# Second attention: where the next image's projections stand in the slots, and statistics an image ahead

## The chip, the cores and the metric

The kernel runs on one core of one Trainium2 chip. The metric is device time in microseconds, median of the runs. The core's engines each work through a queue of their own in order: TensorE (PE), VectorE (DVE), ScalarE (ACT), GpSimd (POOL), and SyncE (SP), which here only issues transfers. They wait for one another through semaphores.

## What is computed

Two transformer blocks follow one another on 8 images of 16 x 16 tokens with 192 channels, in float32. The first has windowed attention (12 heads of 16, windows of 14) and an MLP; the second, which the change touches, has attention over all 256 tokens of an image, 12 heads of 48, with relative positions in two directions:

```
xn = layernorm(x)
q, k, v = xn @ wq + bq, xn @ wk + bk, xn @ wv + bv        # 12 heads of 48
logits = q k^T / sqrt(48) + bias_h + bias_w               # bias from q and relative tables
out = softmax(logits) v;   x2 = x + out @ wo + bo
return x2 + gelu(layernorm(x2) @ w1 + b1) @ w2 + b2
```

## The kernel before

Four stages run one after the other: attention 0, MLP 0, attention 1, MLP 1. x stays on the chip for all 8 images. The change is in attention 1 (`Attention1`, line 1251, derived from `Attention`).

An image takes 12 slots there, one per head u. The softmax of a head is spread over slots as a software pipeline: in slot u, TensorE computes the scores of head u+3 (`pe_scores`, line 670; two matmuls over 80 rows, products recorded on L1270) and transposes the probabilities of head u (`pe_probsT`, L1277); in every second slot it multiplies by the values for two heads (`pe_values`, L1297). VectorE normalises head u+1 (`dve_norm`, L701 and L704) and takes the maximum of head u+3 (`dve_max`, L683); ScalarE takes the exponential of head u+2 (`act_exp`, L693). The transposed probabilities are copied out (`pt_out`, L723) by ScalarE, but by VectorE in slots 3, 7 and 11; ScalarE copies the attention output (`act_ao`, L1305). In slot 1 TensorE runs the output projection of the image before (`pe_back`, L1316) and VectorE adds its result to x (`dve_back`, L781). The last three score groups of an image's slots (9, 10, 11) belong already to the next image.

Beside that, the next image's front is woven into the slots. Its steps are: statistics (`dve_stats`, L404 and L408), reciprocal root on GpSimd (`pool_rstd`, L416 and L418), normalised x (`dve_xhat`, L432), transposes of it (`pe_transpose_x`, L1348), scale and shift with a split in high and low parts (`act_xn`, L1327; `dve_xn`, L1336 and L227/L228), six pairs of query and key projections (`pe_qk`, L1356; ten matmuls a pair, queries to one bank, keys to another), their copies (`act_q`, L1366; `dve_k`, L1374), the products with the relative tables (`pe_rel`, L1412), their copies (`act_rel`, L1431; `dve_rel`, L1439), and two pieces of values (`pe_v`, L1382; `act_v`, L1393; `dve_v`, L1399). Queries, keys and relative rows are scattered into the operands of the scores by DMA: SyncE issues dense rows (L1450, L1454) and half of the relative ones, GpSimd the other half (L1470, `scatter_rel`); `pool_front` waits for all copies of the relative products. A bank of a pair is free again when its copy is done (`g_free`, line 726).

The order of all this is written by hand. `run` (line 786) calls for each slot first `pe_slot`, `act_slot` or `dve_slot`, and then what `pe_fronts`, `act_fronts` and `dve_fronts` (lines 1505 to 1513) list for that slot, for the next image. In the kernel before the pairs stand three, two and one at the ends of slots 3, 4 and 5, the relative products at the end of slot 5, the values at the ends of slots 7 and 8; the statistics of the next image at the end of slot 0, `xhat` inside slot 1 ahead of the add, the transposes inside slot 2 behind the probabilities' transposition, `dve_xn` at the end of slot 2. Image 0's own front runs ahead of the loop (`started` leaves out what MLP 0 has done for it). GpSimd (`run_pool`, line 887) does for each next image the root and then the scatters, then the bias sum (`pool_xbias`, L774).

Of the kernel before, what the change touches and what calls it, by code (L numbers as in the profile page):

```python
# [40 lines left out]
B, H, W, C = 8, 16, 16, 192  # L41
# [57 lines left out]
def image_loop(eng, step):  # L99

    step(Img(0, 0), False, True)
    step(Img(0, 1), True, True)
    for pair in range(1, B // 2 - 1):
        step(Img(pair, 0), True, True)
        step(Img(pair, 1), True, True)
    step(Img(B // 2 - 1, 0), True, True)
    step(Img(B // 2 - 1, 1), True, False)


def each(step, indices):  # L110

    return [lambda eng, n, k=k: step(eng, n, k) for k in indices]
# [13 lines left out]
def build(nc, a, out):  # L126
    with ExitStack() as ctx:
# [512 lines left out]
        class Attention:  # L640
# [145 lines left out]
            def run(self, eng, which, meanwhile=None, between={}, started=False, before_v=None, following=None):  # L786

                fronts = {"pe": self.pe_fronts, "act": self.act_fronts, "dve": self.dve_fronts}[which]
                slot = {"pe": self.pe_slot, "act": self.act_slot, "dve": self.dve_slot}[which]
                for k in sorted(fronts):
                    if started and k <= 2:
                        continue
                    if before_v and k == self.V_SLOT:
                        before_v(eng)
                    for f in fronts[k]:  # L800
                        f(eng, Img(0, 0))
                    if k in between:
                        between[k](eng)
                if meanwhile:
                    meanwhile(eng)
                if which == "pe":
                    for u in range(3):
                        self.pe_scores(eng, Img(0, 0), u)
                elif which == "act":
                    for u in range(2):  # L810
                        self.act_exp(eng, Img(0, 0), u)
                else:
                    for u in range(3):
                        self.dve_max(eng, Img(0, 0), u)
                    self.dve_norm(eng, Img(0, 0), 0)

                def step(n, has_prev, has_next):
                    def ahead(u, k):

                        if u + k < self.NU:  # L820
                            return n, u + k
                        return (n.next(), u + k - self.NU) if has_next else None
                    for u in range(self.NU):
                        slot(eng, n, u, has_prev, ahead)
                        if not has_next:
                            for part in {"pe": {5: ("transpose",)}, "act": {6: ("xn",)},
                                         "dve": {3: ("stats",), 4: ("xhat",), 6: ("xn",)}}[which].get(u, ()):
                                following(eng, part)
                        if has_next:
                            for f in fronts.get(u, ()):  # L830
                                if f not in (self.pe_transpose_x, self.dve_xhat, self.act_xn):
                                    f(eng, n.next())
                    if not has_next:
                        last = len(self.pv_after) - 1
                        if which == "pe":
                            self.pe_values(eng, n, last)
                            self.pe_back(eng, n)
                        elif which == "act":
                            self.act_ao(eng, n, last)
                        else:  # L840
                            self.dve_ao(eng, n, last)
                            self.dve_back(eng, n)
                image_loop(eng, step)

            def groups_at(self, n, u, has_prev):
# [6 lines left out]
            def pe_slot(self, eng, n, u, has_prev, ahead):  # L852
                if ahead(u, 3):
                    self.pe_scores(eng, *ahead(u, 3))
                self.pe_probsT(eng, n, u)
                if u == 2 and ahead(self.NU - 1, 1):
                    self.pe_transpose_x(eng, n.next())
                for m, g in self.groups_at(n, u, has_prev):
                    self.pe_values(eng, m, g)
                if u == self.VALUES_BEHIND and has_prev:  # L860
                    self.pe_back(eng, n.prev())

            def act_slot(self, eng, n, u, has_prev, ahead):
# [44 lines left out]


        class Attention0(Attention):  # L910
            G_USES = (6, 5)
            G_OUTS = (6, 5)
            V_SLOT = 10
            VALUES_BEHIND = 1
# [316 lines left out]
                gather(QR0[p], Q0[p], self.gath)  # L1231

            def setup(self):
                self.qd, self.kd = dense[:, 0:2, :], dense[:, 2:4, :]
                self.reld = [dense[0:GH0 * WS, 4 + 2 * i:6 + 2 * i, :] for i in range(2)]
                self.scat = [sem(f"a0_scatter{i}") for i in range(3)]
                self.relscat = [sem(f"a0_relscat{i}") for i in range(3)]
                self.gath = sem("a0_gather")
                self.xmain = [sem("a0_xm0"), sem("a0_xm1")]
                self.xgath = sem("a0_xgather")  # L1240
                self.pe_fronts = {2: [self.pe_transpose_x], 3: each(self.pe_qk, (0,)), 4: each(self.pe_qk, (1,)),
                                  6: each(self.pe_rel, (1,)), 7: each(self.pe_rel, (0,)), 10: [self.pe_v]}
                self.act_fronts = {2: [self.act_xn], 3: each(self.act_q, (0,)), 4: each(self.act_q, (1,)),
                                   7: [self.act_rel], 10: [self.act_v]}
                self.dve_fronts = {0: [self.dve_stats], 1: [self.dve_xhat], 2: [self.dve_xn], 3: each(self.dve_k, (0,)),
                                   4: each(self.dve_k, (1,)), 6: [self.dve_rel], 10: [self.dve_v]}
# [2 lines left out]


        class Attention1(Attention):
            G_USES = (10, 10)
            G_OUTS = (11, 11)
            V_SLOT = 7
            VALUES_BEHIND = 1

            def pt_engine(self, u):
# [241 lines left out]
            def setup(self):  # L1499
                self.qd, self.kd, self.reld = dense[:, 0:NPAIR, :], dense[:, NPAIR:, :], rel_dense[:]  # L1500
                self.scat, self.relscat = sem("a1_scatter"), sem("a1_relscat")
                self.relscat_w = sem("a1_relscat_w")
                self.x_whole = [sem("a1_x0"), sem("a1_x1")]
                self.xl = sem("a1_xl")
                self.pe_fronts = {2: [self.pe_transpose_x], 3: each(self.pe_qk, (0, 1, 2)), 4: each(self.pe_qk, (3, 4)),
                                  5: each(self.pe_qk, (5,)) + [self.pe_rel], 7: each(self.pe_v, (0,)),
                                  8: each(self.pe_v, (1,))}
                self.act_fronts = {2: [self.act_xn], 3: each(self.act_q, (0, 1, 2)), 4: each(self.act_q, (3, 4)),
                                   5: each(self.act_q, (5,)), 6: [self.act_rel], 7: each(self.act_v, (0,)),
                                   8: each(self.act_v, (1,))}  # L1510
                self.dve_fronts = {0: [self.dve_stats], 1: [self.dve_xhat], 2: [self.dve_xn], 3: each(self.dve_k, (0, 1, 2)),
                                   4: each(self.dve_k, (3, 4)), 5: each(self.dve_k, (5,)), 6: [self.dve_rel],
                                   7: each(self.dve_v, (0,)), 8: each(self.dve_v, (1,))}

        a0 = Attention0(0, lambda n: (ld_x0 if n.index0() else ld_x, 16), xdone[0], L0_UNITS, {6 * q + 5: [q] for q in range(3)})
        m0 = Mlp(0, ACT.Gelu, xdone[0], xdone[1], False)
# [2 lines left out]
        m1 = Mlp(1, ACT.Gelu_apprx_tanh, xdone[2], xdone[3], True)  # L1519
# [130 lines left out]
        def _(pool):  # L1650
# [31 lines left out]
            a1.run_pool(pool, following=lambda e: m1.norm.pool_rstd(e, Img(0, 0)), started=True,  # L1682
                        after_front=lambda e: m1.low_weights(e, nc.gpsimd))
            stage_start(pool, 3)
            m1.run_pool(pool)
# [132 lines left out]
```

## Time and profile before

| | us |
|---|---|
| median of 3 runs | 871.84 |
| lowest, highest | 869.4, 873.34 |
| the profiled execution | 873.07 |
| its span on the core | 871.2 |
| TensorE busy in the span | 768.9 (88%) |
| VectorE busy | 534.5 (61%) |
| ScalarE busy | 436.6 (50%) |
| GpSimd busy | 128.0 (15%) |

The second attention reaches from about 437 to 775 us of the span. A row of the timeline gives start, duration, engine, line and operation, output and inputs, and, in brackets, how long the engine stood idle before it and what it waited for. Matmuls are pipelined, so a row's duration is longer than the distance to the next one.

### The profile page before, as it was taken

To read this page: it belongs to the slowest core of one execution; us is meant where nothing else is said; L and a number is where in the kernel's file an instruction comes from. 1 tells how busy PE (TensorE), PEld (TensorE's weight loads), DVE (VectorE), ACT (ScalarE), POOL (GpSimd) and SP (SyncE) were. 2 spreads that over 40 slices of the span, in tenths; PEclk is the share of its full clock that TensorE was granted. 3 is DMA by queue.
4 is the path that set the end of the run, shared out by engine and by line. 5 is a ranking of instruction groups with operands and counts; after the bars stand their busy time and mean duration, and the time that the engine had idled before them with its cause. 6 is when DMAs were issued, how large, how long until landed. Compare 5 with 4: busy or idle time off the path is not lost.

```text
span 871.2 us, 18544 instructions
## 1 busy us (share of the span) xinstructions
PE 768.9 (88%) x6570; PEld 616.6 (71%) x6570; DVE 534.5 (61%) x1592; ACT 436.6 (50%) x1421; POOL 128.0 (15%) x243
## 2 busy tenths in 40 slices
PE   3679889898998977779979999999999999997998
PEld 2556657575675644678866887878787878766887
DVE  6156777757677677465425576756666666674552
ACT  2035565656556555444434555555556555554432
POOL 7200111101111010141330101010101010101111
PEclk9999999989999997799996999999999999999999
DMA  7312621010210100100040404040404040400001
GB/s 145 70 35 35 156 35 23 14 31 6 37 20 17 26 11 1 37 1 1 2 72 1 75 1 74 2 74 1 74 1 75 1 75 2 75 0 1 20 20 36
DMA packets 39147, 30.06 MB, mean 34 GB/s; under 512 B 12662, under 2 KB 37010, under 8 KB 39056
## 3 DMA queue, kind: packets, MB, share of 16 engines
q1 hardware_dynamic: 36030, 26.55, 16.2%
q0 software_dynamic: 2048, 1.89, 1.2%
q8 instruction: 54, 0.88, 0.4%
q10 hardware_dynamic: 978, 0.43, 0.3%
q14 instruction: 37, 0.30, 0.1%
HBM read 8.77 MB, written 1.57 MB: 12 GB/s over the span
## 4 chain that ended last, share of the span: by engine, by line
PE 71%; DVE 16%; issue 4%; ACT 3%; DMA 2%; POOL 2%; SPq 1%; ACTq 1%; DVEq 0%; POOLq 0%
PE bank L1270 10%; PE bank L526 7%; PE bank L1356 7%; PE bank L1297 5%; PE bank L1145 5%; PE bank L1277 4%; PE bank L976 4%; PE bank L952 4%; PE bank L1316 4%; PE bank L1077 3%; PE bank L1412 3%; DVE Pb L704 3%; DVE xhat L432 2%; PE bank L1003 2%; PE bank L506 2%
## 5 line engine op out<-in xcount | busy, mean ns | idle before, releaser
L693 ACT ACTIVATE Pb<-bank,nmax 128x256 f32<-128x256 f32 (+1 forms) x432 | 192.4, 453 | 90.0 <-DVE nmax L683 87.2
L683 DVE TENSOR_REDUCE nmax<-bank 128x2 f32<-128x392 f32 (+2 forms) x240 | 138.7, 579 | 45.7 <-PE bank L1270 34.0
L704 DVE TENSOR_SCALAR Pb<-Pb,rsum 128x196 f32<-128x196 f32 (+2 forms) x432 | 136.2, 353 | 8.5
L723 ACT COPY area<-bank 98x392 f32<-98x392 f32 (+1 forms) x144 | 77.5, 539 | 84.3 <-PE bank L1277 72.8
L1270 PE MATMUL bank<-QK 80*128 80x256 f32 x384 | 108.2, 407 | 10.6 <-DMA QK<-rel_dense 7.9
L1270 PEld LDWEIGHTS bank<-QK 80*128 80x128 f32 x384 | 69.2, 198 | 32.1 <-issue 16.5
L693 ACT ACTIVATION_READ_ACCUMULATOR Pb<-bank,nmax 128x1 f32 x432 | 87.4, 202 | 0.0
L976 PE MATMUL bank<-ident,Pb 128*98 128x128 f32 x384 | 63.4, 290 | 20.0 <-DVE Pb L704 19.9
L515 ACT ACTIVATE area<-bank,fc1b 128x256 f32<-128x256 f32 x96 | 45.2, 476 | 58.8 <-PE bank L506 51.3
L526 PE MATMUL bank<-fc2w,area 128*128 128x192 f32 x384 | 66.4, 332 | 0.0
L976 PEld LDWEIGHTS bank<-ident,Pb 128*98 128x98 f32 x384 | 41.2, 132 | 34.3 <-DVE Pb L704 29.1
L723 DVE COPY area<-bank 60x128 f32<-60x128 f32 (+2 forms) x96 | 43.3, 451 | 34.2 <-PE bank L979 18.1
L526 PEld LDWEIGHTS bank<-fc2w,area 128*128 128x128 f32 x384 | 63.8, 194 | 0.0
L1277 PE MATMUL bank<-ident,Pb 128*128 128x128 f32 x384 | 59.5, 278 | 1.5 <-DVE Pb L704 1.5
L1277 PEld LDWEIGHTS bank<-ident,Pb 128*128 128x128 f32 x384 | 48.9, 143 | 13.0 <-DVE Pb L704 3.1
L432 DVE TENSOR_SCALAR xhat<-x_all,lnag,lnrs 128x128 f32<-128x128 f32 (+1 forms) x112 | 41.9, 432 | 23.0 <-POOL lnrs L418 22.6
L1297 PE MATMUL bank<-area 128*64 128x256 f32 x384 | 52.8, 396 | 1.3 <-DVE area L723 0.8
L416 POOL TENSOR_SCALAR lnve<-lnag 128x2 f32<-128x2 f32 x32 | 7.8, 242 | 301.5 <-DVE lnag L408 299.4
L506 PE MATMUL bank<-xnT_low,fc_high 128*128 128x256 f32 x192 | 51.3, 288 | 0.0
L952 PE MATMUL bank<-QK 64*128 64x196 f32 x384 | 47.8, 370 | 2.1 <-ACT Pb L693 1.4
L1374 DVE TENSOR_SCALAR dense<-bank,kb 96x256 f32<-96x256 f32 x48 | 23.0, 479 | 43.1 <-PE bank L1356 43.1
L1470 POOL DMA_DIRECT2D QK<-rel_dense x32 | 16.9, 534 | 196.6 <-ACT rel_dense L1431 184.5
(151 smaller groups left out, 1481.6 us busy)
## 6 DMA issues: line engine op xcount, KB each, us to landing
QK<-dense SPq DMA_DIRECT2D x32, 288.0 KB, 6.2
QK<-dense SPq DMA_DIRECT2D x48, 64.0 KB, 2.4
QK<-dense SPq DMA_DIRECT2D x90, 28.0 KB
QK<-rel_dense SPq DMA_DIRECT2D x32, 48.0 KB, 3.3
QK<-rel_dense POOLq DMA_DIRECT2D x32, 48.0 KB, 3.0
out<-x_all SPq DMA_DIRECT2D x8, 192.0 KB, 2.0
x_all<-in_x SPq DMA_DIRECT2D x1, 1344.0 KB, 16.6
QK<-in_c_hot SPq DMA_DIRECT2D x2, 384.0 KB, 5.1
```

What stands on the lines that cost most here:

```text
L506: mm = nc.tensor.matmul(self.hbank[(n.parity * NM + m) % 4][:, 0:T], w, x, start=(i == 0), stop=(i == 4))
L526: mm = nc.tensor.matmul(ybank[:, t * C:(t + 1) * C], hT[n.parity][:, m, t * P:(t + 1) * P], fc2w[self.l][:, m, :], start=(m == 0), stop=(m ...
L683: nc.vector.tensor_reduce(nmax[0:sc.shape[0], u % 3, 0:sc.shape[1]], sc, AX.X, ALU.max, negate=True).then_inc(self.m_rdy, 1)
L693: nc.scalar.activation(Pb[u % 3][0:rows, t, 0:cols], sc[:, t, :], ACT.Exp, bias=nmax[0:rows, u % 3, t:t + 1], accum_out=esum[0:rows, u % 3 ...
L704: nc.vector.tensor_scalar(Pb[u % 3][0:rows, t, 0:keep], Pb[u % 3][0:rows, t, 0:keep], rsum[0:rows, u % 3, t:t + 1], None, ALU.mult).then_i ...
L723: copy(*self.pt_views(u)).then_inc(self.pt[self.pt_engine(u)], 1)
L952: mm = nc.tensor.matmul(S_BANK[(u + j) % 3][:, t * N0:(t + 1) * N0], Q0[p][rows, i, t * P:(t + 1) * P], k, start=True, stop=True)
L976: mm = nc.tensor.transpose(ptb[0:HT0, kc * T + t * P:kc * T + (t + 1) * P], pb[:, t, kc * HT0:(kc + 1) * HT0], ident[:])
L1270: mm = nc.tensor.matmul(S_BANK[u % 3][:, t * T:(t + 1) * T], Q1[p][:, u, t * P:(t + 1) * P], K1[p][:, u, :], start=True, stop=True)
L1277: mm = nc.tensor.transpose(PT_BANK[u % 2][:, kc * T + t * P:kc * T + (t + 1) * P], Pb[u % 3][:, t, kc * P:(kc + 1) * P], ident[:])
L1297: mm = nc.tensor.matmul(O_BANK[64 * j:64 * j + 64, 0:T], V1[p][:, kc, 2 * q + j, :], PT1[:, (2 * q + j) % 4, kc, :], start=(kc == 0), stop ...
L1356: mm = nc.tensor.matmul(G_BANK[b][0:CH, 0:T], w, x, start=(i == 0), stop=(i == 4))
```

## The change

In attention 1 the six pairs are spread over slots 2, 3 and 4, two to a slot: one directly behind the slot's scores, ahead of the transposition of the probabilities (a new list, `mids`), and one at the slot's end. The relative products stay at the end of slot 5, the values go to the ends of slots 6 and 7. The transposes of x go to slot 1 behind the scores, `act_xn` likewise, `dve_xhat` to the end of slot 0, and `dve_xn` to the end of slot 1. Of the key copies (VectorE) those of the first pair of a slot stand at the slot's end, those of the second in the next slot behind the normalisation. The copies of the relative products go to slot 6 ahead of the copies of the probabilities. The statistics are done two images before they are needed by the scores, in slot 10 of the image before the one that uses them, and GpSimd takes the root behind the bias sum. Attention 0 keeps its order.

```
-                for k in sorted(fronts):
-                    if started and k <= 2:
-                        continue
+                mids = {"pe": self.pe_mids, "act": self.act_mids, "dve": self.dve_mids}[which]
+                begun = (self.pe_transpose_x, self.act_xn, self.dve_xn, self.dve_stats, self.dve_xhat) if started else ()
+                if which == "dve" and self.STATS_SLOT is not None:
+                    self.dve_stats(eng, Img(0, 1))
+                for k in sorted({*fronts, *mids}):
...
         class Attention1(Attention):
+            STATS_SLOT = 10
...
+                self.in_slot = ()
+                self.pe_mids = {1: [self.pe_transpose_x], **{2 + i: each(self.pe_qk, (2 * i,)) for i in range(3)}}
+                self.pe_fronts = {**{2 + i: each(self.pe_qk, (2 * i + 1,)) for i in range(3)}, 5: [self.pe_rel],
+                                  6: each(self.pe_v, (0,)), 7: each(self.pe_v, (1,))}
+                self.act_mids = {1: [self.act_xn], **{2 + i: each(self.act_q, (2 * i,)) for i in range(3)},
+                                 6: [self.act_rel]}
+                self.act_fronts = {**{2 + i: each(self.act_q, (2 * i + 1,)) for i in range(3)},
+                                   6: each(self.act_v, (0,)), 7: each(self.act_v, (1,))}
+                self.dve_mids = {**{3 + i: each(self.dve_k, (2 * i + 1,)) for i in range(3)}, 6: [self.dve_rel]}
+                self.dve_fronts = {0: [self.dve_xhat], 1: [self.dve_xn],
+                                   **{2 + i: each(self.dve_k, (2 * i,)) for i in range(3)},
+                                   6: each(self.dve_v, (0,)), 7: each(self.dve_v, (1,))}
+
+            def pe_slot(self, eng, n, u, has_prev, ahead):
+                if ahead(u, 3):
+                    self.pe_scores(eng, *ahead(u, 3))
+                if ahead(self.NU - 1, 1):
+                    for f in self.pe_mids.get(u, ()):
+                        f(eng, n.next())
+                self.pe_probsT(eng, n, u)
+                for m, g in self.groups_at(n, u, has_prev):
+                    self.pe_values(eng, m, g)
+                if u == self.VALUES_BEHIND and has_prev:
+                    self.pe_back(eng, n.prev())
...
+            def dve_slot(self, eng, n, u, has_prev, ahead):
+                if ahead(u, 1):
+                    self.dve_norm(eng, *ahead(u, 1))
+                if ahead(self.NU - 1, 1):
+                    for f in self.dve_mids.get(u, ()):
+                        f(eng, n.next())
+                if self.pt_engine(u) == 1:
+                    self.pt_out(eng, n, u, nc.vector.tensor_copy)
+                if ahead(u, 3):
+                    self.dve_max(eng, *ahead(u, 3))
+                if u == self.VALUES_BEHIND and has_prev:
+                    self.dve_back(eng, n.prev())
+                if u == self.STATS_SLOT and 2 * n.pair + n.par + 2 < B:
+                    self.dve_stats(eng, n.next().next())
+
+            def run_pool(self, eng, following, after_front):
+                self.norm.pool_rstd(eng, Img(0, 1))
+                self.pool_front(eng, Img(0, 0))
+                after_front(eng)
+
+                def step(n, has_prev, has_next):
+                    if has_next:
+                        self.pool_front(eng, n.next())
+                    else:
+                        following(eng)
+                    self.pool_xbias(eng, n)
+                    if 2 * n.pair + n.par + 2 < B:
+                        self.norm.pool_rstd(eng, n.next().next())
+                image_loop(eng, step)
```

ScalarE's slot is changed in the same way (`act_mids` behind the exponential, ahead of the copies).

## Rows read from the trace of the kernel before

**Rows 1.** Window of six images: length, busy PE, PEld, DVE, ACT, POOL, clock, DMA share, GB/s.

```profile
510.37:763.04 252.67, 247.56 (x2282) 202.94 (x2281) 167.74 (x443) 142.94 (x451) 24.93 (x42) 1.00 0.23 39
```

**Rows 2.** Chain of waits: start, duration, engine, output, line, instructions; a pair in slot 5.

```profile
613.23 1.19 PE bank L1356 x10
```

**Rows 3.** Timeline of TensorE at two pairs' borders, slots 3 and 5.

```profile
603.59 0.28 PE L1356 MATMUL bank<-xnT_low,wk_low 128*96 128x256 f32 x1
603.94 0.33 PE L1356 MATMUL bank<-xnH,wq_high 128*96 128x256 f32 x1
...
614.14 0.28 PE L1356 MATMUL bank<-xnT_low,wk_low 128*96 128x256 f32 x1
614.48 0.24 PE L1412 MATMUL bank<-dense,relw_h 96*32 96x48 f32 x2
```

**Rows 4.** Timeline of TensorE: scores of slot 9, first and last image.

```profile
501.19 1.10 PE L1270 MATMUL bank<-QK 80*128 80x256 f32 x4 [0.59 <-DMA QK<-rel_dense]
...
753.87 1.10 PE L1270 MATMUL bank<-QK 80*128 80x256 f32 x4 [0.38 <-ACT Pb L693]
```

**Rows 5.** Timeline behind the output projection: TensorE's next scores, then VectorE.

```profile
598.28 1.03 PE L1270 MATMUL bank<-QK 80*128 80x256 f32 x4
...
598.48 0.56 DVE L781 TENSOR_TENSOR x_all<-bank,xbias 128x384 f32<-128x384 f32 x1 [1.72 <-PE bank L1316]
598.95 0.16 DVE L701 RECIPROCAL rsum<-esum 128x2 f32<-128x2 f32 x1
...
600.28 0.54 DVE L1336 TENSOR_SCALAR xnT<-bank,lnw,lnb 128x256 f32<-128x256 f32 x1
...
601.74 0.48 DVE L228 SCALAR_TENSOR_TENSOR xnT_low<-xnH,low_rows,xnT 128x256 fp32r<-128x256 f32 x1
```

**Rows 6.** Timeline of slot 7: TensorE's transposition, then VectorE's copy and maximum.

```profile
620.84 0.60 PE L1277 MATMUL bank<-ident,Pb 128*128 128x128 f32 x4
...
621.48 0.69 DVE L723 COPY area<-bank 128x512 f32<-128x512 f32 x1 [0.36 <-PE bank L1277]
622.09 0.68 DVE L683 TENSOR_REDUCE nmax<-bank 128x2 f32<-128x512 f32 x1
```

**Rows 7.** The page's groups: busy us, mean ns, idle before; the key copies.

```profile
L1374 DVE TENSOR_SCALAR dense<-bank,kb 96x256 f32<-96x256 f32 x48 | 23.0, 479 | 43.1 <-PE bank L1356 43.1
```

**Rows 8.** Timeline of slots 11 to 1: VectorE, then TensorE's scores of slot 1.

```profile
590.76 0.69 DVE L723 COPY area<-bank 128x512 f32<-128x512 f32 x1 [1.46 <-PE bank L1277]
...
593.29 0.61 DVE L404 BATCH_NORM_STATS2 lnst<-x_all 128x6 f32<-128x192 f32 x2
...
595.65 1.11 DVE L432 TENSOR_SCALAR xhat<-x_all,lnag,lnrs 128x128 f32<-128x128 f32 x4
...
592.97 1.13 PE L1270 MATMUL bank<-QK 80*128 80x256 f32 x4
```

**Rows 9.** Timeline from the relative products' end to slot 9's scores, four engines.

```profile
617.36 1.13 PE L1270 MATMUL bank<-QK 80*128 80x256 f32 x4
...
619.14 1.13 DVE L1439 COPY rel_dense<-bank 64x384 f32<-64x384 f32 x2
...
620.26 0.97 ACT L1431 COPY rel_dense<-bank 64x384 f32<-64x384 f32 x2
...
621.85 2.11 POOL L1470 DMA_DIRECT2D QK<-rel_dense  x4 [26.24 <-ACT rel_dense L1431]
...
627.55 1.10 PE L1270 MATMUL bank<-QK 80*128 80x256 f32 x4 [0.83 <-ACT Pb L693]
```

**Rows 10.** Windows of four us in MLP 0, columns as in rows 1.

```profile
376.00:380.00 4.00, 2.25 (x20) 2.05 (x18) 2.61 (x16) 2.33 (x5) 1.77 (x3) 1.00 0.00 0
380.00:384.00 4.00, 3.28 (x20) 3.12 (x21) 2.78 (x8) 2.06 (x3) 0.59 (x2) 1.00 0.02 4
388.00:392.00 4.00, 1.53 (x12) 1.17 (x11) 2.30 (x8) 1.27 (x3) 1.88 (x3) 1.00 0.00 0
392.00:396.00 4.00, 4.00 (x18) 4.00 (x17) 1.82 (x4) 1.02 (x2) 0.00 (x0) 0.61 0.00 0
```

More of the change, by code:

```diff
@@ L794, in run @@
                 slot = {"pe": self.pe_slot, "act": self.act_slot, "dve": self.dve_slot}[which]
-                for k in sorted(fronts):
-                    if started and k <= 2:
-                        continue
+                mids = {"pe": self.pe_mids, "act": self.act_mids, "dve": self.dve_mids}[which]
[3 more added lines that the diff above has]
+                for k in sorted({*fronts, *mids}):
                     if before_v and k == self.V_SLOT:
                         before_v(eng)
-                    for f in fronts[k]:
-                        f(eng, Img(0, 0))
+                    for f in (*mids.get(k, ()), *fronts.get(k, ())):
+                        if f not in begun:
+                            f(eng, Img(0, 0))
                     if k in between:
@@ L830, in step @@
                             for f in fronts.get(u, ()):
-                                if f not in (self.pe_transpose_x, self.dve_xhat, self.act_xn):
+                                if f not in self.in_slot:
                                     f(eng, n.next())
@@ L910, in build @@
         class Attention0(Attention):
+            STATS_SLOT = None
             G_USES = (6, 5)
@@ L1233, in setup @@
             def setup(self):
+                self.pe_mids, self.act_mids, self.dve_mids = {}, {}, {}
+                self.in_slot = (self.pe_transpose_x, self.dve_xhat, self.act_xn)
                 self.qd, self.kd = dense[:, 0:2, :], dense[:, 2:4, :]
@@ L1251, in build @@
         class Attention1(Attention):
+            STATS_SLOT = 10
             G_USES = (10, 10)
             G_OUTS = (11, 11)
-            V_SLOT = 7
+            V_SLOT = 6
             VALUES_BEHIND = 1
@@ L1504, in setup @@
                 self.xl = sem("a1_xl")
[L1505 to L1510, printed above, removed]
@@ L1511, in setup @@
-                self.dve_fronts = {0: [self.dve_stats], 1: [self.dve_xhat], 2: [self.dve_xn], 3: each(self.dve_k, (0, 1, 2)),
-                                   4: each(self.dve_k, (3, 4)), 5: each(self.dve_k, (5,)), 6: [self.dve_rel],
-                                   7: each(self.dve_v, (0,)), 8: each(self.dve_v, (1,))}
+                self.in_slot = ()
+                self.pe_mids = {1: [self.pe_transpose_x], **{2 + i: each(self.pe_qk, (2 * i,)) for i in range(3)}}
+                self.pe_fronts = {**{2 + i: each(self.pe_qk, (2 * i + 1,)) for i in range(3)}, 5: [self.pe_rel],
+                                  6: each(self.pe_v, (0,)), 7: each(self.pe_v, (1,))}
@@ new lines, in act_slot @@
+            def act_slot(self, eng, n, u, has_prev, ahead):
+                if ahead(u, 2):
+                    self.act_exp(eng, *ahead(u, 2))
+                if ahead(self.NU - 1, 1):
+                    for f in self.act_mids.get(u, ()):
+                        f(eng, n.next())
+                if self.pt_engine(u) == 0:
+                    self.pt_out(eng, n, u, nc.scalar.copy)
+                for m, g in self.groups_at(n, u, has_prev):
+                    self.act_ao(eng, m, g)
+            def dve_slot(self, eng, n, u, has_prev, ahead):
+                if ahead(u, 1):
+                    self.dve_norm(eng, *ahead(u, 1))
+                if ahead(self.NU - 1, 1):
+                    for f in self.dve_mids.get(u, ()):
+                        f(eng, n.next())
+                if self.pt_engine(u) == 1:
[6 more added lines that the diff above has]
+                    self.dve_stats(eng, n.next().next())
@@ L1681, in _ @@
                 nc.gpsimd.memset(v[:, :, :, D1:64], 0.0).then_inc(prep_pool, 1)
-            a1.run_pool(pool, following=lambda e: m1.norm.pool_rstd(e, Img(0, 0)), started=True,
+            a1.run_pool(pool, following=lambda e: m1.norm.pool_rstd(e, Img(0, 0)),
                         after_front=lambda e: m1.low_weights(e, nc.gpsimd))
```

## Prediction

> **What bounds the kernel now.** I read the profile from coarse to fine. First the table of windows over six whole images of the second attention [rows 1]: TensorE is busy 247.56 of 252.67 us at a granted clock of 1.00 (its upper level, 2.4 GHz), VectorE 167.74, ScalarE 142.94. So in this stage nearly any microsecond in which TensorE stands is a microsecond of the span, and the other two have about a third of their time free. The window runs from the start of one image's output projection to the start of the projection six images on, so an image takes 252.67 / 6 = 42.11 us. Next the chain of waits: a q/k pair of ten matmuls that nothing holds up takes 1.19 us, 0.12 a matmul [rows 2]. Then TensorE's timeline, read for places where a matmul starts later than its predecessor allows. An image has four small ones among the six pairs and one larger ahead of slot 9.
>
> The small ones: two pairs follow each other directly, and the second waits until its bank is copied out. The last matmul of the first pair starts at 603.59, the next not at 603.71 but at 603.94: 0.23 late. Before the relative-position products it is 614.14 to 614.48, 0.22 late [rows 3]. The four of this image are 0.23, 0.13, 0.23 and 0.22: 0.81 us per image. A busy share doesn't show them, since a matmul's own 0.28 covers its end.
>
> The larger one: the scores of slot 9 belong to the next image and need its scattered relative rows. TensorE stands there in six of seven images, 0.59 in the first and 0.38 in the last, 0.56 on average over the seven [rows 4], plus about 0.15 hidden by the modelled end of the matmul before: I take 0.73. Together 0.81 + 0.73 = 1.54 us per image is all that the change can remove.
>
> **The change part by part.** No matmul, copy or byte is added; pieces change place in three in-order queues (TensorE, VectorE, ScalarE), and GpSimd's reciprocal root moves. What a moved piece stands behind is therefore the whole matter.
>
> *Removed, small waits.* With one pair behind a slot's scores and one at its end, a transposition or a score product of the next slot lies between any two pairs. A score group is 1.03 long and a key copy 0.48 [rows 5, 7], so those four waits go, except where the copy itself is late (B below): -0.81.
>
> *Removed, wait ahead of slot 9.* Today the products end at 617.36, VectorE copies its half at 619.14 for 1.13, ScalarE its half only at 620.26 behind a probability copy and an output copy, and GpSimd issues the scatters at 621.85; the scores start at 627.55 [rows 9]. So the last copy ends 3.87 after the products (620.26 + 0.97 - 617.36), and the scores start 6.32 after that. The change puts ScalarE's copy ahead of those two and VectorE's ahead of the maximum: the later one should end about 0.15 + 1.13 = 1.3 after the products. The rest of the way kept, the rows are there at 1.3 + 6.3 = 7.6; TensorE arrives there no sooner than today's 10.2 less the wait, 9.2 at this image (the value pieces move from slots 7 and 8 to 6 and 7 but stay inside this stretch). A margin of 1.6 us, so this wait goes: -0.73. On SyncE the relative scatters queue behind the dense ones, which wait for the last query and key copies; those come a slot's work earlier against the products than today, so the relative ones move up with GpSimd's.
>
> *Added, A: the first pair behind the output projection.* The projection is in slot 1 on TensorE, and VectorE adds its result in slot 1 too. The new order hangs the normalised input (`dve_xn`) at the end of slot 1, so behind that add; the first pair now stands in slot 2 directly behind the scores. Today the projection ends by 598.28, where scores start; the add starts 598.48 and the next operation 598.95; the four operations of `dve_xn` take from 600.28 to 601.74 + 0.48, 1.94 us [rows 5]. In the new order they'd run from 598.95 to 600.89, and with a hand-over of 0.05 (a transposition of 0.60 at 620.84 is taken up at 621.48 [rows 6]) the pair may start at 600.94. TensorE has only the scores to do meanwhile, 598.28 + 1.03 = 599.31, or 0.15 less with the drain. It stands 1.6 to 1.8; I take 1.7. Today transposes, a value product, scores and another transposition cover this. Queued behind the standing pair are slot 2's transposition and value product, and nothing on TensorE passes it. Image 0 has no projection of an image before it: A falls on images 1 to 6.
>
> *Added, B: the fourth pair in slot 3.* VectorE's slot 3 is: normalise, key copy of pair 1, copy of the transposed probabilities (unit 3 is VectorE's), maximum, key copy of pair 2. The fourth pair's key half needs the last of these. Slot 7 has the same sequence today: transposition at 620.84, copy at 621.48, maximum at 622.09 for 0.68 [rows 6]. So the key copy begins some 1.85 after the transposition starts and, with 0.48 [rows 7], ends at 2.33. TensorE wants it after its transposition (0.4 to 0.6) and the query half of five matmuls (0.6 by the 1.19 for ten), at 1.0 to 1.2. It stands 1.2 to 1.4; I take 1.35, on images 0 to 6. The copies of slots 2 and 4 have a value product of TensorE's to run beside, and no such wait.
>
> *Added, C: the transposes of x in slot 1.* They follow the scores there, and need `dve_xhat` at the end of VectorE's slot 0. VectorE reaches that end at 593.29 (there the statistics stand today), and xhat's four operations last 1.11: until 594.40. Its place there hangs on the probability copy that it takes up at 590.76, so it doesn't come sooner. The scores run from 592.97, and TensorE is through them between 593.9 and 594.1 [rows 8]. A wait of 0.3 to 0.5; 0.4, and at most 0.7 if maxima slip.
>
> *Statistics an image ahead.* 0.61 of statistics and their aggregation leave slot 0 for slot 10, where VectorE then waits for a transposition anyway (1.46 idle ahead of 590.76 [rows 8]): free. GpSimd's root no longer lies between statistics and xhat, but VectorE had other work meanwhile; nothing is gained there. Before image 0 they stand ahead of the first key copy: between 0 and 0.9, and I take 0.2, as that copy's readers come a pair later.
>
> *Sum.* Images 1 to 6: 1.7 + 1.35 + 0.4 - 1.54 = +1.91 each, 11.5. Image 0: 1.35 - 1.54 = -0.2. Start: +0.2. Total +11.5 us. The profiled execution took 873.07 (span 871.2), 1.23 above the median of the three; against it 884.6, against the median 871.84 + 11.5 = **883.3 us**.
>
> **The rivals.** *TensorE's clock falls at A.* In the four microseconds from A on TensorE would be busy for about 4 - 1.7 = 2.3. Earlier in this trace 2.25 busy of four left the clock at 1.00, while 1.53 of four was followed by a mean of 0.61 [rows 10], half clock at first, 1.2 GHz. Time at 0.61 costs 0.39 x 4 = 1.6 us; six times that is 9.4: 892.7. Against it: A's stretch is nearer the row that kept the clock. [...]
>
> *The wait ahead of slot 9 stays.* If the scatters land 1.6 us later than laid out, because SyncE's and GpSimd's issues meet the dense ones, 0.73 x 7 = 5.1 comes back: 888.4.
>
> *Not slower: TensorE makes up the time.* If the slots behind A and B are paced not by TensorE but by the chain of maximum, exponential and normalisation, that chain runs ahead while TensorE stands, and the slots after it close up. The place is slots 4 to 8; the price is A and B given back, at most 3.05. The point from which it decides is 1.91 given back per image; all of it gives (0.4 - 1.54) x 6 - 1.54 + 0.2 = -8.2, 863.6. Against it speaks the busy share [rows 1]: 98.0% leaves (252.67 - 247.56) / 6 = 0.85 us of idle per image, and the larger part of that is the wait ahead of slot 9. With half given back it is (1.91 - 1.52) x 6 - 0.87 + 0.2 = +1.7, 873.5, no change that can be told.
>
> *The change does nothing.* The waits would then just move, and A + B + C equal 1.54; it would take the k copies and the add to come in half of their measured times. I give that no chance of its own.
>
> **How the numbers follow.** The forecast as laid out: 0.72. With the ends of its terms, A 1.6 to 1.8, B 1.2 to 1.4, C 0 to 0.7 and removed 1.37 to 1.54, an image costs +1.26 to +2.53, and with image 0 and the start it is 879 to 888. Clock: 0.10 (892.7). Scatters: 0.05 (888.4). Time made up: 0.13, of it 0.06 for most (faster) and 0.07 for about half (same). The range of 8 in 10 takes in the forecast, the scatters and part of half given back, and leaves most of the clock's case out: 876 to 891. A measurement of this kernel tells some 0.5% (4.4 us) from no change: slower than 876.2 has 0.72 + 0.10 + 0.05 = 0.87, the same 0.07, faster 0.06.
>
> **What would show it.** In the profile after: the period of the projections about 44 us in place of 42.1; TensorE idle about 1.7 ahead of the first pair of an image with `xnT_low` as releaser (A), and over 1 us inside the fourth pair with the key copy L1374 as releaser (B); a short wait for xhat ahead of the transposes (C); none ahead of slot 9's scores; no 0.35 spacing between pairs; granted clock still 1.00. I am wrong if the first pair doesn't stand behind the add, if the period is under 42.5, or if the clock in the stage is below 0.95.

## The result and the profile after

The changed kernel takes 882.76 us (median of 4 runs, 879.78 to 883.45), the kernel before beside it 870.66: a ratio of 1.0128, with a 95% interval of 1.0092 to 1.0164. It is slower, by 12.1 us. The forecast was 883.3. The profiled execution of after took 882.57 (span 880.7).

The same window as in [rows 1], from the first output projection of the second attention to the seventh. Columns: length, busy PE, PEld, DVE, ACT, POOL, clock, DMA share, GB/s.

```profile
508.69:773.59 264.90, 247.32 (x2278) 203.42 (x2277) 159.58 (x437) 143.19 (x449) 23.94 (x40) 0.99 0.22 37
```

Against 252.67 the six images take 12.23 us more, while TensorE's busy time is the same (247.32 and 247.56, the slower clock of two images, below, among it), so its idle time grew from 5.1 to 17.6 us. Which waits these are, the view of waits tells for TensorE in that stretch (output, what it waited for, us in all, times, longest):

```profile
PE bank L1363 <- DVE xnT_low L228: 9.9, 6, 1.6
PE bank L1363 <- DVE dense L1381: 7.1, 6, 1.2
```

There are no others. (C does not show there: it falls among the four transposes of x, whose modelled lengths cover it.) The first line is A of the prediction, 1.64 us in each of six images, the second B, 1.19 in each (L1363 is the pair's matmul, L1356 before; L1381 the key copy, L1374 before). The wait ahead of slot 9 [rows 4] and the small ones at the pairs' borders [rows 3] are gone. The chain of waits shows how A, B and C come about. Columns: start, duration, engine, output, line, instructions; the image of 641.67, which is one of those with full clock throughout.

```profile
641.83 3.92 PE bank L1323 x24
645.77 0.06 DVE x_all L781
...
646.25 0.54 DVE xnT L1343
646.78 0.47 DVE xnH L1343
...
647.37 0.43 DVE xnT_low L227
647.79 0.41 DVE xnT_low L228
...
648.24 1.41 PE bank L1363 x10
...
653.31 1.17 PE bank L1363 x10
654.48 0.45 PE bank L1284 x4
...
654.95 0.69 DVE area L723
655.64 0.60 DVE nmax L683
656.24 0.40 DVE dense L1381
...
656.68 0.83 PE bank L1363 x5
...
682.92 0.60 DVE nmax L683
683.52 1.03 DVE xhat L432 x4
...
684.60 0.55 PE bank L1355 x3
```

A: the projection ends, VectorE adds, the four operations of `dve_xn` follow it, and only then the pair starts, 2.49 us after the projection's last matmul (648.24 - 641.83 - 3.92). In that time TensorE has one score group. B: the transposition of slot 3 is followed by copy, maximum and key copy on VectorE, and the five matmuls of the key half wait for the last. C: the transposes of x wait for xhat, which stands behind a maximum. In before the chain passes through TensorE alone, but for the small waits and the one ahead of slot 9; here VectorE stands in it three times an image.

The periods from projection to projection, in us:

| | 1 | 2 | 3 | 4 | 5 | 6 |
|---|---|---|---|---|---|---|
| before | 41.92 | 42.25 | 42.19 | 41.99 | 42.58 | 41.74 |
| after | 43.73 | **45.33** | 43.92 | 43.75 | **45.29** | 42.88 |

In periods 2 and 5 the granted clock is 0.96, in the others 1.00. The waits there are as long as in the others; the clock is a cost of its own. Windows of four us that end and begin at A's end, in image 2 and image 3:

```profile
555.00:559.00 4.00, 2.35 (x15) 1.90 (x13) 2.34 (x6) 0.00 (x0) 0.00 (x0) 1.00 0.00 0
559.00:563.00 4.00, 4.00 (x20) 3.27 (x22) 2.40 (x8) 1.06 (x2) 0.00 (x0) 0.57 0.03 6
600.32:604.32 4.00, 2.36 (x15) 1.90 (x13) 2.34 (x6) 0.00 (x0) 0.00 (x0) 1.00 0.01 4
604.32:608.32 4.00, 4.00 (x32) 3.30 (x33) 2.40 (x8) 1.76 (x4) 0.00 (x0) 1.00 0.00 0
```

The same work and the same 1.64 us wait ahead: one time the clock stands near half (1.2 GHz of 2.4) for most of the next four us and 20 instructions are done, the other time 32 at full clock.

### The profile page after: what moved, and what is told of

Read it like the earlier page. It is cut to its first block, busy times and chain, and to the rows that moved or that the text cites. A ratio compares the mean times of both kernels' runs of the same rounds, so it can differ in the third digit from the quotient of the medians.

```text
span 880.7 us, 18544 instructions
## 1 busy us (share of the span) xinstructions
PE 765.9 (87%) x6570; PEld 614.8 (70%) x6570; DVE 526.9 (60%) x1592; ACT 438.3 (50%) x1421; POOL 128.0 (15%) x243
## 4 chain that ended last, share of the span: by engine, by line
PE 67%; DVE 21%; issue 4%; ACT 2%; POOL 2%; DMA 1%; ACTq 1%; SPq 0%; DVEq 0%; POOLq 0%
PE bank L1277 8%; PE bank L526 7%; PE bank L1363 7%; PE bank L1304 5%; PE bank L1149 5%; PE bank L1284 4%; PE bank L980 4%; PE bank L956 4%; PE bank L1323 4%; DVE nmax L683 4%; DVE xhat L432 4%; PE bank L1081 3%; DVE Pb L704 3%; PE bank L1419 3%; DVE area L723 2%
## 5 line engine op out<-in xcount | busy, mean ns | idle before, releaser
L704 DVE TENSOR_SCALAR Pb<-Pb,rsum 128x196 f32<-128x196 f32 (+2 forms) x432 | 128.6, 335 | 8.5
L1277 PE MATMUL bank<-QK 80*128 80x256 f32 x384 | 106.1, 402 | 6.2 <-DMA QK<-rel_dense 6.2
L1373 ACT ACTIVATE dense<-bank,qb 96x256 f32<-96x256 f32 x48 | 22.6, 471 | 74.9 <-PE bank L1363 74.9
```

The source lines that it names most:

```text
L704: nc.vector.tensor_scalar(Pb[u % 3][0:rows, t, 0:keep], Pb[u % 3][0:rows, t, 0:keep], rsum[0:rows, u % 3, t:t + 1], None, ALU.mult).then_i ...
L1277: mm = nc.tensor.matmul(S_BANK[u % 3][:, t * T:(t + 1) * T], Q1[p][:, u, t * P:(t + 1) * P], K1[p][:, u, :], start=True, stop=True)
```

## The experiments

Ratios are against the kernel before on the same chip, with 95% intervals. The stage is the window over six images as above, 252.67 us in before and 264.90 in after.

**After again.** No edit: do the two slow periods come back in the same images?

> The changed kernel itself beside the kernel before on this chip, as the base for the edits of it. Theory: ratio 1.0128 as on record, and the clock falls behind wait A in some images of six and not in others (two in the profile on record, 1.5 us each); where it falls the period is about 45.3, elsewhere about 43.8. Rival (the two long images come from something else, a transfer or the image's place): images 2 and 5 are long again, at the same granted clock as the others.

885.78 us, 1.0133 [1.0094, 1.0171]. Periods 43.71, 45.34, 43.99, 43.77, 45.30 and 42.88: again the second and the fifth, at a clock of 0.96. So the falls belong to this kernel and are no accident of one execution.

**A alone taken away.** After, with VectorE's `dve_xn` of slot 1 ahead of the add of the projection:

```
- self.dve_fronts = {0: [self.dve_xhat], 1: [self.dve_xn], ...
+ self.dve_fronts = {0: [self.dve_xhat], ...
  # dve_slot, ahead of the add (dve_back)
+ if u == 1 and ahead(self.NU - 1, 1):
+     self.dve_xn(eng, n.next())
```

> The changed kernel with one edit: VectorE does the normalised input (dve_xn) in slot 1 ahead of the add of the projection, not behind it. Theory (TensorE paces, each wait of it is paid in full): wait A ahead of the first pair, 1.64 idle and about 0.15 more under the drain, goes on images 1 to 6, -10.8 us: 882.8 - 10.8 = 872.0, period of the projections 42.1. Rival (the slots behind make up for the wait, softmax chain as the pace): the time stays within 2 us of 882.8, and the slots behind A get longer by what A loses. Wait B (1.19 idle at the fourth pair's key half) stays as it is under both.

869.86 us, 0.995 [0.9922, 0.9979]. Timeline of VectorE at one image's slot 1 (start, duration, line, output and inputs, wait ahead):

```profile
595.71 0.48 DVE L228 SCALAR_TENSOR_TENSOR xnT_low<-xnH,low_rows,xnT 128x256 fp32r<-128x256 f32 x1
597.98 0.56 DVE L781 TENSOR_TENSOR x_all<-bank,xbias 128x384 f32<-128x384 f32 x1 [1.79 <-PE bank L1323]
```

TensorE's timeline, scores and first pair of slot 2 and the key half of the fourth pair:

```profile
597.78 1.03 PE L1277 MATMUL bank<-QK 80*128 80x256 f32 x4
598.46 0.47 PE L1363 MATMUL bank<-xnH,wq_high 128*96 128x256 f32 x1
...
607.02 0.36 PE L1363 MATMUL bank<-xnH,wk_high 128*96 128x256 f32 x1 [1.19 <-DVE dense L1381]
```

The window of the six images:

```profile
510.16:761.10 250.94, 242.70 (x2278) 201.54 (x2277) 159.68 (x437) 142.96 (x449) 23.89 (x40) 1.00 0.23 39
```

The input is normalised before the projection ends, in a gap in which VectorE then still waits 1.79 us. The pair follows the scores without a wait, B stays at 1.19, the clock is 1.00 throughout. In one image (period 42.52, the others 41.84 to 41.88 and 40.94 for the last) the scores of slot 9 wait again, 0.51 for the relative rows. The stage falls from 264.90 to 250.94: 13.96 us, of which about 11 are A and 3 the clock (below). The order of two entries in VectorE's queue, not the slots of the pairs, makes this kernel slower than before or faster.

**B alone taken away.** After, with the second key copy of slot 3 ahead of the probability copy (the lists written out by slot and pair, the calls of `each` left away):

```
- self.dve_mids = {3: (1,), 4: (3,), 5: (5,), ...   # slot: key copies of these pairs
+ self.dve_mids = {3: (1, 2), 4: (3,), 5: (5,), ...
- self.dve_fronts = {..., 2: (0,), 3: (2,), 4: (4,), ...
+ self.dve_fronts = {..., 2: (0,), 4: (4,), ...
```

> The changed kernel with one edit: in VectorE's slot 3 the key copy of pair 2 stands right behind that of pair 1, ahead of the copy of the probabilities and the maximum. Theory: wait B, 1.19 idle and about 0.15 under the drain, goes on images 0 to 6, 1.34 x 7 = -9.4 us: 873.4; wait A stays 1.64. Rival (made up in the slots behind): within 2 us of 882.8. A third way: the copy of the probabilities, now later, holds a value product, and half of the gain goes.

876.76 us, 1.0038 [1.0009, 1.0067]. The wait for `dense` is gone, A stays (9.9 us in all). Periods 42.46, 42.42, 44.15, 43.98, 44.04 and 43.13: about 1.3 less than in after where the clock is the same, but now four have a clock of 0.96 instead of two. Its second and third period, by neighbouring windows:

```profile
550.78:593.20 42.42, 40.65 (x382) 33.55 (x382) 26.75 (x75) 23.96 (x77) 4.15 (x7) 1.00 0.23 39
593.20:637.35 44.15, 42.38 (x382) 34.88 (x382) 26.62 (x75) 23.97 (x77) 4.15 (x7) 0.96 0.21 37
```

The same instructions, and in both about 1.77 us without TensorE (42.42 - 40.65; 44.15 - 42.38). The second takes 1.73 us more and TensorE is busy 1.73 us longer: that is the clock alone. So removing B was worth 7 x 1.3 = 9.1 us, of which two further falls took some 3 back.

**Both taken away.** The two edits together:

> The changed kernel with both edits, dve_xn ahead of the add and key copy 2 ahead of the copy of the probabilities. Theory: the two waits add up, -10.8 - 9.4 = -20.2 us: 862.6, below the kernel before by 8, since its own waits (0.81 + 0.73 an image) stay removed. Rival (waits not additive, another engine takes over as the pace): no lower than 868.

861.12 us, 0.9856 [0.981, 0.9902]. The window of the six images:

```profile
509.59:752.24 242.65, 241.85 (x2278) 201.40 (x2277) 158.76 (x437) 142.97 (x449) 23.88 (x40) 1.00 0.24 41
```

The gains add: after's no-fall period of 43.8 less A 1.9 less B 1.3 is 40.6, and the periods are 40.50 to 40.76 (39.63 for the last). TensorE is idle for 0.80 us in 242.65.

**C as well.** The same, with xhat ahead of slot 0's maximum (`dve_mids = {0: [self.dve_xhat], ...}` in place of `dve_fronts`):

> The kernel with waits A and B taken away, and xhat in VectorE's slot 0 ahead of the maximum. Theory: the transposes of x in slot 1 start directly behind the scores and take 0.53 to the next transposition, not 0.1 later and 0.81: 0.3 to 0.4 us on six images, -2 us against the kernel without A and B, period 40.2. Rival (the maximum of head 3, 1.1 us later, holds its exponential and the transposition in slot 3): a new wait there of up to 1 us, slower by up to 6.

**858.51 us**, 0.982 [0.9785, 0.9856]: faster than both kernels, 1.8% under before. Against after it is 0.982 / 1.0128 = 0.970. The window of the six images:

```profile
506.12:746.23 240.11, 240.11 (x2278) 201.75 (x2277) 159.30 (x439) 143.90 (x453) 23.88 (x40) 1.00 0.24 41
```

Busy for all of 240.11 us: no wait of TensorE is left in this window. C is worth 40.53 - 40.05 = 0.48 by the second periods, and the change without A, B and C takes (252.67 - 240.11) / 6 = 2.09 us an image away. Behind this window, from the seventh projection to the eighth, this execution takes 29.24 us at a clock of 0.94, the kernel without A and B 27.61 at 1.00: a fall of the clock in the last image, 1.6 us, that is no part of the 240.11.

**A longer A.** Six statistics operations of VectorE into a spare tile, which nothing reads, between the add and `dve_xn`, in images 1 to 6; it decides between a TensorE that pays each wait and one that makes up time (the semaphore of these six is left out here).

```
+ for i in range(6):
+     nc.vector.bn_stats(spare[:], self.norm.x(n, 0))
```

> The changed kernel with six more statistics of 128x192 into a spare tile on VectorE between the add and dve_xn, on images 1 to 6: about 0.31 each and a semaphore, 1.9 to 2.4 us more in wait A. Theory (TensorE paces, a longer wait is paid in full): period +1.9 to +2.4, and with the clock as it was +11 to +14 us over the changed kernel. With the clock: idle A of 3.6 to 4 us; if the fall of the granted clock hangs on how long TensorE stands, it now falls behind A in all six images, not two, at some 1.5 us each, together +17 to +21. Rival (the slots behind make up): under +5.

906.06 us, 1.0376 [1.0332, 1.042]. Timeline of TensorE at two of the six pairs:

```profile
519.50 0.41 PE L1364 MATMUL bank<-xnH,wq_high 128*96 128x256 f32 x1 [3.88 <-DVE xnT_low L228]
...
567.00 0.36 PE L1364 MATMUL bank<-xnH,wq_high 128*96 128x256 f32 x1 [3.88 <-DVE xnT_low L228]
```

The window over the six images:

```profile
510.69:795.44 284.75, 253.51 (x2278) 207.07 (x2277) 171.95 (x473) 142.95 (x449) 23.88 (x40) 0.96 0.22 35
```

The wait grew by 3.88 - 1.64 = 2.24. The periods are 47.50 to 47.75 (46.63 for the last): against after's 43.8 without a fall that is 3.8, and against its 45.3 with one, 2.3. So the added wait is paid in full, and the clock now falls in all six images, at 3.8 - 2.24 = 1.6 us each. Nothing is made up.

**The wait ahead of slot 9: which copy?** The prediction put this wait down to the late copies of the relative products. Four kernels test it. In the first, before has those copies first in slot 6 and nothing else changed:

```
  # act_slot and dve_slot, ahead of the probability copies
+ if u == 6 and ahead(self.NU - 1, 1):
+     self.act_rel(eng, n.next())      # dve_rel on VectorE
```

> The kernel before with one part of the change alone: the copies of the relative products in slot 6 go ahead of the probability copy and the output copy (ScalarE) and of the maximum (VectorE). Theory: the wait ahead of slot 9, 0.73 an image, goes and nothing else moves: 870.7 - 0.73 x 7 = 865.6; at the least 0.56 x 7 = 3.9, 866.8. Rival (that wait hangs on the scatters' transfers, not on the copies): no difference, and the same idle time of about 0.6 ahead of those scores.

872.98 us, 0.9993 [0.996, 1.0025]: nothing. TensorE still stands ahead of slot 9's scores (timeline, two of the images):

```profile
500.96 1.10 PE L1275 MATMUL bank<-QK 80*128 80x256 f32 x4 [0.56 <-DMA QK<-rel_dense]
...
668.67 1.10 PE L1275 MATMUL bank<-QK 80*128 80x256 f32 x4 [1.06 <-DMA QK<-rel_dense]
```

The view of the tile `rel_dense`, its scatters from issue to landing over the whole kernel:

```profile
DMA to landing us min/median/max: 4.5/5.5/6.3
```

In before the same line reads 2.2/3.1/5.8. Ahead of the relative scatters SyncE issues the dense ones, of queries and keys, once the sixth pair is copied: at the image of [rows 9] at 613.75, in before at 614.42. Behind these SyncE began on the relative ones 4.30 us later (618.05) and not 6.97 (621.39), so 2.7 us sooner; but they took 2.4 us longer from issue to landing. The last dense scatters and the relative ones of that image, with the copies early:

```profile
L1459 SPq DMA_DIRECT2D QK<-dense x2: 674/1090/1507, 615.1 to 616.7; - x2
DMA to landing us min/median/max: 6.7/7.2/7.6
...
L1475 SPq DMA_DIRECT2D QK<-rel_dense x4: 593/602/1126, 618.0 to 620.5; - x4
DMA to landing us min/median/max: 5.1/5.5/6.0
```

The dense rows are there only at 616.7 + 7.6 = 624.3, and the last relative ones at 626.1, 0.25 ahead of the scores. So the sixth pair's place was tried next, in before, at the end of slot 4 in place of slot 5:

```
- 4: each(self.pe_qk, (3, 4)), 5: each(self.pe_qk, (5,)) + [self.pe_rel],
+ 4: each(self.pe_qk, (3, 4, 5)), 5: [self.pe_rel],     # act_q, dve_k alike
```

> The kernel before with one edit: the sixth pair and its copies go from the end of slot 5 to the end of slot 4, so that a score group and a transposition, some 1.4 us, lie between it and the relative products, and the dense scatters start that much earlier against slot 9. Copies of the relative products as before. Theory 1 (copies): idle ahead of slot 9 stays 0.4 to 0.9. Theory 2 (dense scatters): it goes; with the 0.22 ahead of the relative products that becomes 0.23 between pairs, 0.6 to 0.7 an image, -4 to -5 us.

869.07 us, 0.996 [0.9935, 0.9986]; the stage takes 250.19. The wait is smaller, 0.16 to 0.39 where it is left. And with both edits:

> Both: the kernel before with the sixth pair a slot earlier and the copies of the relative products first in slot 6. Theory 1 and theory 2 alone say the same as for the sixth pair alone (0.4 to 0.9 idle; none). Theory 3, both are needed since the later of the two sets the wait: idle here gone, but with either edit alone still there; then about -5 us here.

865.48 us, 0.9922 [0.9886, 0.9957]. The window of the six images:

```profile
504.93:752.29 247.36, 246.10 (x2282) 202.37 (x2281) 159.03 (x443) 143.49 (x451) 25.12 (x42) 1.00 0.24 40
```

No wait is left ahead of slot 9. The first edit is worth 0.09 us an image ((252.67 - 252.15) / 6), the second 0.41, both 0.89: more than their sum. The trace's times of issue and landing tell why. Means over seven images, in us behind an image's first dense scatter:

| | relative scatters begin | last dense one lands | last relative one lands |
|---|---|---|---|
| before | 7.1 | 10.5 | 12.7 |
| relative copies early | 4.5 | 10.9 | 12.6 |
| sixth pair early | 8.2 | 10.3 | 13.4 |
| both | 5.5 | 10.6 | 12.5 |
| after | 5.5 | 10.7 | 12.6 |

In every image the last relative scatter lands behind the last dense one, by 1.5 to 3.6 us, so it is always the relative rows that the scores wait for. But whether issued 4.5, 5.5 or 7.1 us behind the first dense scatter, they are there at 12.5 to 12.7; only begun at 8.2 they come later. So the start of the dense scatters sets the wait, and the relative copies' place counts only once that start is earlier: the pair's move brings the dense scatters 1.0 us forward (19.0 behind the projection for 20.0), and without the copies' move 0.6 of that is lost. The change moved both. The reverse in the kernel with A and B taken away, where the relative copies go back to their late place and the value pieces to slots 7 and 8 while the sixth pair stays early:

> The kernel with both waits A and B taken away, but the copies of the relative products back behind the probability copy and the output copy in slot 6, and the values back in slots 7 and 8, as in the kernel before. Theory 1, the copies set the wait ahead of slot 9: about 0.7 idle comes back there in each image, +5 us on the kernel without A and B. Theory 2, the dense scatters set it (they go out 1.4 us earlier against slot 9 since the last pair stands a slot earlier): no idle there, time as without the edit within 1 us.

863.87 us, 0.9876 [0.983, 0.9922], against 0.9856 with them early; the waits that come back are 0.40 and 0.36 in two of seven images, and the stage takes 244.46 in place of 242.65. With the pairs early, the relative copies' place is worth 0.3 us an image at most.

**The statistics alone.** Before, with the statistics of the norm in slot 10 of the image before, and GpSimd's root an image ahead.

> The kernel before with one part of the change alone: the statistics in slot 10 of the image before, GpSimd's root behind the bias sum. Theory (VectorE had other work where the root was awaited, and waits for a transposition anyway in slot 11): no difference, within 1.5 us of the kernel before; xhat starts some 0.9 us earlier and its transposes start when they did. Rival (the root was on the path): 0.3 to 0.5 us an image, -2 to -4 us.

874.0 us, 0.999 [0.9963, 1.0018], the stage 252.35: this part of the change does nothing to the time, as laid out.

## Why the prediction was right, and where its terms were off

The time (883.3 forecast, 882.76 measured), the sign and the mechanism held. Term by term, us per image; the measured ones are differences of periods between the kernels that differ in that one part:

| term | forecast | measured | from |
|---|---|---|---|
| removed | -1.54 | -2.09 | before to the kernel without A, B, C |
| A, images 1 to 6 | +1.7 | +1.9 | after to `dve_xn` ahead of the add, periods without a fall (43.73 to 41.88) |
| B, images 0 to 6 | +1.35 | +1.3 | that kernel to both taken away (41.84 to 40.53) |
| C, images 1 to 6 | +0.4 | +0.5 | that one to xhat ahead as well (40.53 to 40.05) |
| clock | 0 | +1.5 in two images | after, periods 2 and 5 to 1, 3 and 4 |

From the first scores of the stage to the seventh projection before takes 762.88 - 459.32 = 303.56 us, after 773.59 - 458.81 = 314.78: +11.22. The measured terms give 6 x 1.9 + 7 x 1.3 + 6 x 0.5 - 7 x 2.09 + 2 x 1.5 = +11.9, and the forecast terms +11.3. So the sum was met partly because two errors of opposite sign met in it: too little removed (7 x 0.55 = 3.9 us) and no fall of the clock (3.0 us). Without the falls after would have been about 3 us faster than forecast. That the time was met to 0.5 us is luck beyond that: the four runs of before beside it lie between 869.4 and 873.34. (The profiled executions differ by 9.5, less than the medians: ahead of the stage after is 0.6 shorter, and behind its last projection 1.2, 79.5 for 80.7; the change touches neither.)

**A** is right in place and size. The idle time shown is 1.64; the removed time is 1.9. In the chains the first pair starts 6.41 behind the projection's start (648.24 - 641.83) and with A taken away 4.77 (598.81 - 594.04), 1.64 sooner, and it takes 1.41 and not 1.18. Its steps (add, then `dve_xn`, then the pair) are the chain shown above, and the experiment that swaps the first two removes it whole.

**B** and **C** are right. B's idle time is 1.18 to 1.19 in all seven images, and moving one copy past two others removes it. Two waits in a queue that paces the span add up: taking away A, B and both gave 1.9, 1.3 and 3.2.

**Removed, small waits and order: mis-sized.** In the chain of one image the steps can be compared with the kernel in which nothing else is left. Before, image of 594.38 (42.19 us):

```profile
601.20 1.06 PE bank L1270 x4
...
603.94 2.88 PE bank L1356 x20
...
619.94 1.06 PE bank L1270 x4
...
627.55 1.10 PE bank L1270 x4
```

With A, B and C taken away, image of 586.23 (40.18 us):

```profile
595.13 0.86 PE bank L1277 x4
...
602.36 1.34 PE bank L1363 x10
603.70 0.86 PE bank L1277 x4
...
612.05 0.86 PE bank L1277 x4
```

All six pairs with the waits at their borders take 8.16 in the first and 7.47 in the second: 0.69 less (forecast 0.81). The twelve score groups take 11.60 and 11.13: 0.47 less, to which the prediction gave nothing. A score group right behind a value product or the relative products takes 1.06, behind a pair, a value piece or a transposition 0.86 (why was not tried), and the change puts pairs and value pieces between the two (each of those pays 0.17 behind a value product, and that is in the sums). The value pieces with the wait ahead of slot 9 take 0.85 less (3.79 and 2.94; forecast 0.73). Together 2.01, the difference of the two periods.

**Removed, the wait ahead of slot 9: right that it goes, wrong in part why.** The step "The rest of the way kept, the rows are there at 7.6" failed: the way did not keep its length. With the copies early alone the relative scatters began 2.6 us sooner behind the dense ones and landed 0.1 sooner (table above), 5.5 us after issue and not 3.1, and the wait stayed. The prediction noted that the relative scatters queue behind the dense ones, but not that their landing then follows the dense scatters' start and hardly their own issue. Nor was there a margin of 1.6 us: in after the last relative rows land 0.27 to 0.97 ahead of slot 9's scores, where scores that wait follow a landing by 0.24. That it is the dense scatters under way that hold the relative ones fits all these kernels, but no run took them away. It is more than SyncE's order of issue: the half that GpSimd issues came as late (medians of 5.3 us to landing for 3.0, SyncE's 5.7 for 3.3).

**The clock: a rival whose price was right and whose form was wrong.** The prediction gave it 0.10, all six images or none. It came in two of six, at 1.5 us each (forecast 1.6), the same two in both profiles of this kernel. The row that spoke against it (2.25 busy of four us left the clock at 1.00 [rows 10]) doesn't decide: with 2.35 of four ahead, the clock fell in one image and was kept in the next. The Trainium skill, "TensorE: Matmul & The Clock Gate", section "HAM oscillation — how this bites in real kernels", describes a loop in which each burst of matmuls begins cold after a wait of some 3 to 5 us. This case agrees with it at a wait of 3.88 us, in six images of six; at 1.64 us, shorter than the waits there, the clock still fell in two of six. What decides it at 1.64 us stays open: taking B away, behind A in every image, changed two falls to four, and no run varied one thing that decides it.

**Image 0, the start and the statistics.** Of the start +0.1 is seen (from the stage's start to the first scores 459.32 - 437.65 = 21.67, now 458.81 - 437.02 = 21.79; forecast +0.2). Image 0 came out better than its terms by about 1.1 us: to slot 9 it saves 1.93 (41.87 to 39.94), and B less the removed time explains 0.8. The clock comes back earlier there; windows of three us in which it rises, of before:

```profile
471.00:474.00 3.00, 3.00 (x14) 2.25 (x14) 1.91 (x6) 1.95 (x6) 0.00 (x0) 0.50 0.00 0
474.00:477.00 3.00, 3.00 (x19) 2.06 (x18) 2.26 (x7) 1.37 (x6) 0.00 (x0) 0.86 0.00 0
```

And of after:

```profile
467.50:470.50 3.00, 3.00 (x12) 2.61 (x11) 2.84 (x9) 2.12 (x8) 0.00 (x0) 0.50 0.00 0
470.50:473.50 3.00, 2.90 (x20) 2.25 (x20) 2.66 (x8) 1.94 (x7) 0.00 (x0) 0.98 0.00 0
```

Half clock ends some 15.5 us behind the first scores in before (474.8) and some 11.8 in after (470.6). The direction fits the 1.1; why it ends earlier was not tried.

**The other rivals fell.** That TensorE makes up time: the longer A is paid in full. That the slot-9 wait stays: it is gone in all images of after's profile, and 0.2 us is left in one image of the second profile of the same kernel.

## What to carry to other kernels

When work is moved to another slot, look not at its own engine but at what its producers now stand behind: here the pairs were well placed, and two entries of VectorE's queue, the normalisation behind an add that needs TensorE's last result and a key copy behind a copy and a maximum, turned a gain of 2 us an image into a loss. Three such entries put the other way round gave 858.51 us with no operation less. Before a wait for a transfer is put down to its late issue, look at what is under way when it is issued, and at landing times: here scatters issued 2.6 us sooner landed 0.1 us sooner, until the larger ones ahead of them began sooner too.

## What the runs showed of the hardware

- Equal waits of 1.64 us, with 2.35 us of matmuls in the four us up to their end, were followed by full clock in some turns of the loop and by a stretch at a mean of 0.57 in others, repeatably in the same turns; a wait of 3.88 us was followed by a fall in all six. One fall cost 1.5 to 1.7 us. In the kernel without A, B and C the clock fell once too, in the last image.
- Relative scatters (48 KB each) issued 2.6 us sooner behind the dense ones (288 KB each) landed 5.5 instead of 3.1 us after issue: all but 0.1 us of the lead was lost, for those of GpSimd as for those of SyncE.
- A group of four score matmuls took 1.06 us behind a value product and 0.86 behind a pair or a transposition, with the same operands.
